# Casting part of the expert weights to bfloat16 in DRAM ahead of a mixture-of-experts stage

## What was changed

Of the 192 chunks of the routed experts, 106 are first cast by DMA from the float32 input to a bfloat16 tensor in DRAM: 42 of the 128 of gate and up (two or three of each round's 8) and all 64 of down. The casts are issued on GpSimd's queue, at most two under way: 6 during K and V, 75 during attention (5 in each pair from the first on), 3 in the last pair, 6 during the output projection, 16 during the shared expert's gate and up. GpSimd waits for all of them before the first load of an expert chunk. Loads of those 106 chunks read bfloat16. The rows of the slots are transposed three chunks after their gather is issued instead of one; the staging of the residual has four buffers instead of two, in `xlnT`'s place, and its first loads wait for the end of gate and up of the shared expert.

```diff
+XLATE = 3
+NU = 4
+
+
+CAST_PAIR = 5
+N_CAST = 6 + CAST_PAIR * (NPAIR - 1) + 3 + 6 + NC1
+
+N_CAST1 = N_CAST - NE * NC2
+CASTS = [(cc, ex) for cc in range(NC1) for ex in sorted((0, 4, 2, 6, 1, 5, 3, 7)[
+    :N_CAST1 * (cc + 1) // NC1 - N_CAST1 * cc // NC1])]
+CASTS += [(cc, ex) for cc in range(NC1, NC1 + NC2) for ex in range(NE)]
+assert len(CASTS) == N_CAST
...
+        self.d_cast = [dram(f"cast_dram{k}", [128, 4096], BF16) for k in range(N_CAST)]
...
-        self.stg = [at(f"stg{i}", [128, 1024], F32, W8 + 4 * KB * i) for i in range(2)]
+        self.stg = [at(f"stg{i}", [128, 1024], F32, R1 + 4 * KB * i) for i in range(NU)]
...
+    n_cast = 0
+
+    def cast():
+
+        nonlocal n_cast
+        cc, ex = CASTS[n_cast]
+        if n_cast >= 2:
+            e.wait_ge(S[f"cast{n_cast % 2}"], 16 * (n_cast // 2))
+        src = m.d_wgu[ex, cc] if cc < NC1 else m.d_wdn[ex, cc - NC1]
+        e.dma_start(out=m.d_cast[n_cast], in_=src).then_inc(S[f"cast{n_cast % 2}"], 16)
+        n_cast += 1
 
     for n in range(NBLK + 2):
         if n == 1:
@@ -245,6 +272,8 @@
         src = m.d_xbt[:, n * BT:(n + 1) * BT] if n < NBLK else m.d_xot[:, (n - NBLK) * BT:(n - NBLK + 1) * BT]
         e.dma_start(out=m.xring[(n + 1) % 3].rearrange("p (c t) -> p c t", c=NDC),
                     in_=src.rearrange("(c p) t -> p c t", p=128)).then_inc(S[f"x{(n + 1) % 3}"], 16)
+        if 3 <= n < 9:
+            cast()
     e.dma_start(out=m.rw_sb, in_=m.d_rw).then_inc(S["rwl"], 16)
 
     e.wait_ge(S["vp"], 4 * NBLK)
@@ -257,11 +286,19 @@
 
             e.wait_ge(S["sc"], 48 * 8)
             load_wo(e, m, S, 2)
+        if pair >= 1:
+
+            for j in range(CAST_PAIR):
+                e.wait_ge(S["sc"], 48 * (pair - 1) + 40 // CAST_PAIR * j + 1)
+                cast()
 
     e.wait_ge(S["qp"], 2 * NPAIR - 1)
     load_wo(e, m, S, 0)
     e.wait_ge(S["qp"], 2 * NPAIR)
     load_wo(e, m, S, 1)
+    for j in range(3):
+        e.wait_ge(S["sc"], 48 * (NPAIR - 1) + 8 * j + 1)
+        cast()
 
     e.wait_ge(S["cs"], 2 * NPAIR)
     load_wo(e, m, S, 3)
@@ -274,6 +311,9 @@
     e.wait_ge(S["sc"], 48 * NPAIR)
     shared(0)
     shared(1)
+    for i in range(6):
+        e.wait_ge(S["wm"], 4 * (i + 1))
+        cast()
 
     e.wait_ge(S["wm"], 32)
     for k in range(2, 8):
@@ -289,22 +329,31 @@
     e.wait_ge(S["slr"], 16)
     e.wait_ge(S["xls0"], 64)
     e.wait_ge(S["xls1"], 64)
+
+    for j in range(3):
+        e.wait_ge(S[f"x1s{j}"], (48, 48, 32)[j])
+
+    def rows(b):
+        if b >= 1:
+            e.wait_ge(S["tt"], 16 + 2 * b)
+        e.indirect_dma_start(m.xrow, None, m.d_xln,
+                             bass.IndirectOffsetOnAxis(ap=m.slot_sb[:, 2 * b:2 * b + 1], axis=0)
+                             ).then_inc(S["xr"], 16)
+
+    rows(0)
     for k in range(NC1):
-        if k < NSB:
-            if k >= 1:
-                e.wait_ge(S["tt"], 16 + 2 * k)
-            else:
-
-                for j in range(3):
-                    e.wait_ge(S[f"x1s{j}"], (48, 48, 32)[j])
-            e.indirect_dma_start(m.xrow, None, m.d_xln,
-                                 bass.IndirectOffsetOnAxis(ap=m.slot_sb[:, 2 * k:2 * k + 1], axis=0)
-                                 ).then_inc(S["xr"], 16)
 
         e.wait_ge(S["rwc"], 2 * (k + 1))
         shared(8 + k)
-
-
+        cast()
+        if 1 <= k - XLATE + 1 < NSB:
+            rows(k - XLATE + 1)
+    for b in range(NC1 - XLATE + 1, NSB):
+        rows(b)
+
+
+    e.wait_ge(S["cast0"], 16 * ((N_CAST + 1) // 2))
+    e.wait_ge(S["cast1"], 16 * (N_CAST // 2))
     for cc in range(NC1 + NC2):
         for ex in range(NE):
             if cc == 0:
@@ -312,7 +361,10 @@
             else:
 
                 e.wait_ge(S["bk"], NSB * (cc - 1) + ex + 8)
-            src = m.d_wgu[ex, cc] if cc < NC1 else m.d_wdn[ex, cc - NC1]
+            if (cc, ex) in CAST_AT:
+                src = m.d_cast[CAST_AT[cc, ex]]
+            else:
+                src = m.d_wgu[ex, cc] if cc < NC1 else m.d_wdn[ex, cc - NC1]
             e.dma_start(out=m.ring[ex], in_=src).then_inc(S[f"rg{ex}"], 16)
         if cc > NC1:
...
-    e.wait_ge(S["xls0"], 64)
-    e.wait_ge(S["xls1"], 64)
-    e.wait_ge(S["tt"], 16)
+
+    e.wait_ge(S["rwc"], 2 * NC1)
 
     def half_in(u):
-        e.dma_start(out=m.stg[u % 2], in_=m.d_x1[:, u * 1024:(u + 1) * 1024]).then_inc(S[f"ul{u % 2}"], 16)
-
-    half_in(0)
-    half_in(1)
+        e.dma_start(out=m.stg[u % NU], in_=m.d_x1[:, u * 1024:(u + 1) * 1024]).then_inc(S[f"ul{u % NU}"], 16)
+
+    for u in range(NU):
+        half_in(u)
     for u in range(16):
         e.wait_ge(S["da"], 4 * (u + 1))
-        e.dma_start(out=m.d_res[:, u * 1024:(u + 1) * 1024], in_=m.stg[u % 2]).then_inc(S[f"us{u % 2}"], 16)
-        if u + 2 < 16:
-            e.wait_ge(S[f"us{u % 2}"], 16 * (u // 2 + 1))
-            half_in(u + 2)
-
-    e.wait_ge(S["us0"], 128)
-    e.wait_ge(S["us1"], 128)
+        e.dma_start(out=m.d_res[:, u * 1024:(u + 1) * 1024], in_=m.stg[u % NU]).then_inc(S[f"us{u % NU}"], 16)
+        if u >= 1 and u + 3 < 16:
+
+            e.wait_ge(S[f"us{(u - 1) % NU}"], 16 * ((u - 1) // NU + 1))
+            half_in(u + 3)
+
+    for j in range(NU):
+        e.wait_ge(S[f"us{j}"], 64)
...
+    def turn_rows(b):
+
+        e.wait_ge(S["xr"], 16 * (b + 1))
+        turn(16 + 2 * b, m.xrow, 0)
+        turn(17 + 2 * b, m.xrow, 1)
+
     for k in range(NC1):
         e.wait_ge(S[f"rg{k % 8}"], 16 * (k // 8 + 1))
         w = m.ring[k % 8]
@@ -630,11 +688,8 @@
                 t = mm(m.ps_w[2 + th], w[:, c * 256 + 128:c * 256 + 256],
                        m.xlnT[:, c * NT + th * 512: c * NT + (th + 1) * 512], c == 0, c == NDC - 1)
             t.then_inc(S["rwc"], 1)
-        if k >= 1:
-
-            e.wait_ge(S["xr"], 16 * k)
-            turn(16 + 2 * (k - 1), m.xrow, 0)
-            turn(17 + 2 * (k - 1), m.xrow, 1)
+        if k >= XLATE:
+            turn_rows(k - XLATE)
     e.wait_ge(S["hh"], 2 * NC1)
     for q in range(NC2):
         k = NC1 + q
@@ -648,6 +703,8 @@
                 t = mm(m.ps_w[n % 4][:, 0:256], m.hsT[:, f * NT + i * 128: f * NT + (i + 1) * 128],
                        w[:, f * 256:(f + 1) * 256], f == 0, f == NC1 - 1)
             t.then_inc(S["dmm"], 1)
+        if NC1 + q - XLATE < NSB:
+            turn_rows(NC1 + q - XLATE)
...
+    def copy_rows(b):
+        e.wait_ge(S["tt"], 16 + 2 * b + 2)
+        e.copy(xs3[:, 8:16, b * 128:(b + 1) * 128], m.ps_t[1].rearrange("p (c t) -> p c t", c=8)
+               ).then_inc(S["xt1"], 1)
+
     for k in range(NC1):
         for th in range(2):
             n = 2 * k + th
@@ -809,11 +872,10 @@
             if n >= 2:
                 e.wait_ge(S["hh"], n - 1)
             e.activation(m.s1[th], m.ps_w[th], AF.Silu).then_inc(S["si"], 1)
-        if k >= 1:
-            b = k - 1
-            e.wait_ge(S["tt"], 16 + 2 * b + 2)
-            e.copy(xs3[:, 8:16, b * 128:(b + 1) * 128], m.ps_t[1].rearrange("p (c t) -> p c t", c=8)
-                   ).then_inc(S["xt1"], 1)
+        if k >= XLATE:
+            copy_rows(k - XLATE)
+    for b in range(NC1 - XLATE, NSB):
+        copy_rows(b)
...
+        if g == 0:
+
+            for j in range(NU):
+                e.wait_ge(S[f"us{j}"], 64)
...
     for n in range(64):
         u = n // 4
-        r = m.stg[u % 2][:, (n % 4) * 256:(n % 4 + 1) * 256]
+        r = m.stg[u % NU][:, (n % 4) * 256:(n % 4 + 1) * 256]
         if n % 4 == 0:
-            e.wait_ge(S[f"ul{u % 2}"], 16 * (u // 2 + 1))
+            e.wait_ge(S[f"ul{u % NU}"], 16 * (u // NU + 1))
         e.wait_ge(S["dmm"], n + 1)
         e.tensor_tensor(r, m.ps_w[n % 4][:, 0:256], r, ALU.add).then_inc(S["da"], 1)
+        if n % 8 == 7 and NC1 + n // 8 - XLATE < NSB:
+            copy_rows(NC1 + n // 8 - XLATE)
```

More of the change, by code:

```diff
@@ L30 @@
 NC2 = 8
+XLATE = 3
[7 more added lines that the diff above has]
+assert len(CASTS) == N_CAST
+CAST_AT = {c: k for k, c in enumerate(CASTS)}
 class Mem:
@@ L830, in copy_h_after @@
             copy_h(4 * (n // NSB) + b // 4)
-    e.wait_ge(S["us0"], 128)
-    e.wait_ge(S["us1"], 128)
+    e.wait_ge(S["xls0"], 64)
+    e.wait_ge(S["xls1"], 64)
     for n in range(NSB * NC1):
@@ L1058, in dve_program, with copy_rows @@
     xs3 = m.xsT.rearrange("p (c t) -> p c t", c=NDC)
+    def copy_rows(b):
+        e.wait_ge(S["tt"], 16 + 2 * b + 1)
+        e.tensor_copy(xs3[:, 0:8, b * 128:(b + 1) * 128], m.ps_t[0].rearrange("p (c t) -> p c t", c=8)
+                      ).then_inc(S["xt0"], 1)
     for k in range(NC1):
```

## The computation

```python
# x: [2, 4096, 2048] f32; 32 heads, 8 kv heads of 64; 8 experts, D = F = 2048
x = x + attention(layernorm(x)) @ Wo          # causal, rope
h = layernorm(x)
logits = h @ router_w
expert = argmax(logits); score = sigmoid(max(logits))
xs = h * score
for e in range(8):
    xe = where(expert == e, xs, 0)
    out += where(expert == e, (silu(xe @ gate_w[e]) * (xe @ up_w[e])) @ down_w[e], 0)
shared = silu(h @ shared_gate_w) * (h @ shared_up_w) @ shared_down_w
x = x + out + shared
```

## Where the time went without the edit

| | |
|---|---|
| time, median of 3 runs | 3124.65 us (3117.53 to 3157.9) |
| the profiled execution's own time | 3119.11 us |
| its span (slowest core; all cores 3067.7 to 3117.6) | 3117.6 us |
| PE busy | 2398.7 us (77%) |
| ACT busy | 971.4 us (31%) |
| DVE busy | 926.7 us (30%) |
| POOL busy | 223.9 us (7%) |
| q0 (GpSimd's DMA queue) | 284.75 MB, 54.5% of the 16 engines' span |
| q1 (SyncE's DMA queue) | 73.12 MB, 7.6% |
| chain that ended last | PE 49%, DMA 35%, ACT 7% |

### One profiled run, no edit

One profiled execution on the slowest core, in us unless ns is written; L12 is line 12 of the kernel. 1 busy time (PEld: TensorE's weight loads), 2 busy tenths in 40 slices (PEclk: granted clock), 3 DMA queues, 4 the chain that ended last, 5 costly groups with the idle time before them and its releaser, 6 DMA issues.

```text
span 3117.6 us, 45058 instructions; the slowest of 8 cores (3067.7 to 3117.6 us)
## 1 busy us (share of the span) xinstructions
PE 2398.7 (77%) x14050; PEld 1318.4 (42%) x14050; DVE 926.7 (30%) x1564; ACT 971.4 (31%) x1385; POOL 223.9 (7%) x340
## 2 busy tenths in 40 slices
PE   2999799999999889599987676676676766566654
PEld 1444323333333234244676454454454544444443
DVE  5666646665666554211111000000010100000000
ACT  2333378888888842111101111111111110000000
POOL 0000000000000000111000000000010000121111
PEclk8999999999999989799999787678788777766676
DMA  9354400000200354855576988979899899999997
GB/s 144 51 72 62 48 15 14 15 8 15 41 15 8 55 143 162 135 107 111 129 178 139 151 137 146 157 133 160 148 154 158 142 159 166 192 206 191 193 195 178
DMA packets 108961, 360.77 MB, mean 116 GB/s; under 512 B 12240, under 2 KB 67152, under 8 KB 78288
## 3 DMA queue, kind: packets, MB, share of 16 engines
q0 software_dynamic: 60544, 284.75, 54.5%
q1 hardware_dynamic: 48208, 73.12, 7.6%
HBM read 581.20 MB, written 45.11 MB: 201 GB/s over the span
## 4 chain that ended last, share of the span: by engine, by line
PE 49%; DMA 35%; ACT 7%; issue 6%; DVE 2%; another core or an unknown queue 1%; POOL 0%; ACTq 0%; DVEq 0%; POOLq 0%; SPq 0%
DMA places<-wgu_l 18%; PE ps_w L674 14%; DMA places<-wdn_l 12%; PE ps_w L430 11%; ACT pslot L769 6%; PE ps_sc L430 5%; PE ps_ca L430 4%; PE ps_v L430 4%; PE ps_q L430 3%; PE ps_cb L430 3%; PE ps_k L430 2%; DMA res_dram<-stg 1%; PE ps_ssq L430 1%; PE ps_sum L430 1%; DMA stg<-x_dram 1%
## 5 line engine op out<-in xcount | busy, mean ns | idle before, releaser
L674 PE MATMUL ps_w<-places,xsT 128*128 x3840 | 592.1, 314 | 276.0 <-DMA places<-wgu_l 257.9
L769 ACT ACTIVATE pslot<-ps_sc,consts_sb 128x1024 bf16<-128x1024 f32 (+15 forms) x768 | 615.7, 854 | 92.4 <-PE ps_sc L430 77.4
L674 PEld LDWEIGHTS ps_w<-places,xsT 128*128 128x128 bf16 x3840 | 419.8, 110 | 429.1 <-issue 310.0
L674 PE MATMUL ps_w<-places,hT 128*128 x1920 | 328.4, 346 | 211.3 <-DMA places<-wdn_l 186.9
L839 ACT ACTIVATE sl<-ps_w,slot_sb 128x128 f32<-128x128 f32 x240 | 88.2, 368 | 905.6 <-PE ps_w L674 905.6
L674 PEld LDWEIGHTS ps_w<-places,hT 128*128 128x128 bf16 x1920 | 232.3, 121 | 307.2 <-issue 239.5
L1086 DVE SCALAR_TENSOR_TENSOR h<-ps_w,slot_sb,sl 128x128 bf16<-128x128 f32 x240 | 84.1, 350 | 805.0 <-ACT sl L839 805.0
L430 PE MATMUL ps_sc<-qslot,k_sb 64*128 64x512 bf16 (+15 forms) x1536 | 254.3, 325 | 33.2 <-ACT pslot L769 27.5
L430 PE MATMUL ps_ca<-pslot,v_sb 128*128 128x512 bf16 (+15 forms) x768 | 247.9, 326 | 26.6 <-DVE pslot L980 24.3
L430 PE MATMUL ps_cb<-pslot,v_sb 128*128 128x512 bf16 (+15 forms) x768 | 241.1, 318 | 0.0
L430 PE MATMUL ps_w<-xlnT,places 128*128 128x512 bf16 x1024 | 225.2, 381 | 0.0
(11 more groups left out here) (127 smaller groups left out, 1935.3 us busy)
## 6 DMA issues: line engine op xcount, KB each, us to landing
places<-wgu_l POOLq DMA_DIRECT2D x128, 1024.0 KB, 23.4
places<-wdn_l POOLq DMA_DIRECT2D x64, 1024.0 KB, 28.0
places<-sgu_l POOLq DMA_DIRECT2D x16, 1024.0 KB, 11.4
yc_dram<-yst SPq DMA_DIRECT2D x24, 640.0 KB, 37.4
xown<-xbt POOLq DMA_DIRECT2D x5, 2048.0 KB, 19.6
wqslab<-wq_l POOLq DMA_DIRECT2D x16, 512.0 KB, 6.1
wo_sb<-wo_l POOLq DMA_DIRECT2D x4, 2048.0 KB, 15.9
xt<-xtok SPq DMA_DIRECT2D x8, 1024.0 KB, 5.7
```

Of the source, the lines that this page charges most:

```text
L674: t = e.add_instruction(mybir.InstMatmult(name=e.bass.get_next_instruction_name(), ins=[w, x], outs=[out], start_tensor_calc=c == 0, stop_ ...
L769: e.activation(m.pslot[n_ex % NP].rearrange("p (h q) -> p h q", h=2)[:, :, lo:512], m.ps_sc[n_ex % 2].rearrange("p (h q) -> p h q", h=2)[: ...
```

## Timing with the edit

New time over old: 0.9593, so faster.

The change took 2992.2 us (median of 4 runs, 2972.68 to 3001.47) beside 3121.09 us (3107.57 to 3157.9) for the kernel before: ratio 0.9593, 95% interval 0.9517 to 0.9668, so 4.1% faster. Some executions are slow, with the granted clock of one die lower, and the ratios here leave them out: one of the four of the kernel before (3157.9 us) and one of the four with the slab ahead (3003.33 us). The profiled execution has a span of 2982.0 us (core 4).

A forecast was written before the change was run, and what follows sets the result against it. The prediction took the routed experts to be paced by their DMA loads: 3125 us, less 130 in gate and up and 155 in down, plus 45 for the casts' costs, gives 2885 us, within 2780 to 3010.

The forecast's parts named there:

- The main cause of the gain: Routed experts: loads set the pace; each of 106 bfloat16 chunks saves 3.1 us, 130 us in gate and up.
- The limit in down: Routed experts' down: 198 us of DMA saved, but a round nears TensorE's own 31 us, so 155 us counted.
- the price of a cast from DRAM to DRAM: Mostly attention: 6.2 us per cast, 31 us per 46 us pair, so the casts fit.
- a few us late: Attention: the slab load behind the fifth cast comes late by a few us, within the 45 us of costs.
- 45 us for everything ahead of the experts: Slab delay, fuller DMA in shared gate and up, wait for all casts and later residual loads: 45 us together.
- The late casts: Shared expert's gate and up: DMA share rises from 0.56 to about 0.98, its cost within the 45 us.
- The strongest way to the other side: Attention: casts cost 12.4 us, pairs 65 instead of 46 us, growth 285 us, total 3150; slower by over 2%: 0.07.

The follow-up runs named there:

- the slab ahead: The change with each pair's Wq slab issued one pair earlier, before the five casts in its way, nothing else moved: 2947.78 us, ratio 0.947 to the kernel before.

## Looking back

### Why the prediction was right in direction and nearly twice too hopeful in size

The forecast was 2885 us, 240 us less; the kernel took 2992.2 us, 129 us less than before (0.9593, interval 0.9517 to 0.9668). Two errors partly cancelled, and that was luck. The stages ahead of the routed experts cost 173 us more than forecast (218 instead of 45), and the routed experts gained 68 us more (353 instead of 285).

**The main cause of the gain, right.** The routed experts were paced by the DMA of their weight chunks, and a chunk read as bfloat16 takes half the DMA time. The two stages fell from 886 + 562 to 745 + 350 us, 353 us less. With all casts made but the float32 read as before they took 886.1 + 562.3 us: nothing else of the change makes them faster. The forecast price was 3.1 us saved per chunk; 141 us over 42 chunks of gate and up is 3.4, and 212 us over 64 of down is 3.3.

**The limit in down, mis-sized through the cut of the stage.** The forecast took a round of down as 64 us, saw it shrink toward TensorE's own 31 us, and so held back 43 of 198 us. TensorE's own time was forecast well: it was busy for 32 us of a round afterwards. But down had taken 562 us, not the 516 us of the window that began 46 us late, so a round was 70 us. It fell to 43.7 us, close to the forecast's own 45, and the full saving had room: 212 us, not 155. What TensorE waited for in down, before and after:

```profile
PE ps_w L674 <- DMA places<-wdn_l: 186.9, 55, 5.1
```

```profile
PE ps_w L731 <- DMA places<-cast_dram: 35.0, 24, 2.7
```

Part of the saving is clock: PEclk in down rose from 0.70 to 0.92 of 2.4 GHz as the waits shrank, and the same 1920 matmuls were busy for 256.5 instead of 328.4 us. With float32 reads the clock stood at 0.70 again. The Trainium skill, "TensorE: Matmul & The Clock Gate", "Part 1: The HAM clock gate", says that the default state is throttled and that activity releases the throttle; the trace agrees, with 0.70 where the engine waited most and 0.92 where it waited less.

**The step that failed: the price of a cast from DRAM to DRAM.** The forecast took 6.2 us, the price of a load that casts on its way to SBUF, so that five casts and a slab (the 0.5 MB of query weights that a pair of heads needs, 3.1 us) would be 34 us of work in a pair of 46 us. The transfers already there were few: a share of 0.12 over attention, 0.07 in the pair that the forecast read. With the slab issued early and five casts per pair, the queue was full (share 1.00) and moved 45.58 MB in 400 us, 114 GB/s instead of 169. A pair then took 51.1 us, which leaves 9.6 us for a cast. This is the price in a full queue: with four casts per pair the shortest landed 7.9 us after its issue. So a price per cast, added up, was not enough; what the full queue moves sets the limit. Cutting the copies into packets of half the size left bytes, share and attention's length where they were. Written to SBUF instead, in quarters with at most one cast under way, the casts of attention fitted beneath it, and the queue moved 52.63 MB in 400 us. This points to the write to DRAM as the cause; that run changed the pieces and the number under way too, so the write alone isn't shown.

An estimate by bytes of DRAM touched: a cast load reads 2 bytes for each written, 2 x 169 = 338 GB/s; a bfloat16 transfer 1 x 334; the full queue, with 40 casts that read 2 and write 1, 8 slabs and a 2.1 MB load that read 2, 346 GB/s. The Trainium skill, "HBM Reference", "Specifications (TRN2)", gives about 358 GB/s per core when both cores of a domain stream, and the three numbers lie just below that. Two rows don't fit a fixed limit: the casts to SBUF touched 2 x 141 = 282 GB/s at share 0.93, and a cast that lands in 7.9 us touches 398. No run tested the reading by itself.

**The slab "a few us late" and 45 us for everything ahead of the experts.** The stages ahead grew by 218 us in the profile, attention by 124. Two causes of about one size, taken away one after the other:
- Order. The slab for the next pair was issued behind the pair's fifth cast, about 12 us ahead of its use, and landed 19 us after its issue; TensorE waited 14 times, 110 us. With the slab issued one pair earlier and nothing else moved, attention fell from 855 to 792 us and the kernel took 2947.8 us.
- Capacity. With the slab early and five casts, the DMA share of attention was 1.00. With four casts attention took 731.0 us, as without any, and the kernel took 2918.8 us. Four casts with the slab late were not run, so how the two add up in the other order is open.

The waits cost clock as well: PEclk in attention was 0.96 before, 0.88 in the change and 0.96 again with the slab early and four casts, and TensorE's busy time 661, 682 and 663 us.

**The late casts were the other loss.** The forecast saw the DMA share of the shared expert's gate and up rise to 0.98 (measured: 0.88) and priced it at little. But token tiles, row gatherings and chunk loads then arrive late, and GpSimd, which issues them all, stands in a wait for a cast. Without the 22 casts behind attention the output projection and the shared expert took 513 us instead of 630, gate and up of the routed experts 72 us more, and the kernel 2926.8 us. These 22 cost more than they return (117 against 72 us).

**The strongest way to the other side** was a cast of 12.4 us that stretches attention by 285 us. Its mechanism, a cast in DRAM dearer than a cast load, was there in part: 9.6 us in a full queue, and 124 us of growth, half of which was the order of issue and not the price. (By the forecast's own numbers that way led to 2885 + 285 = 3170 us, not 3150.)

### What to carry to other kernels

Work moved under a compute stage has to be priced in that stage: take what a full queue of this kind of transfer moves on all cores at once, not the rate of another kind, compare the stage's bytes with its length, and leave room for the transfers already there. With the slab issued early, four casts per pair were free in attention and the fifth was not. A small transfer that the next step waits for is issued ahead of the bulk on its queue, and the engine that issues it must not stand in a wait for the bulk. Ask for each piece moved whether its new place costs more than it saves at the old one. And cut stages at their first instruction: a window 46 us late gave down a limit that it didn't have.

### What the runs showed of the hardware

- On all 8 cores, a full queue of DMAs that cast float32 to bfloat16 within DRAM (share 1.00, two under way) moved 114 GB/s written, slabs included; loads that cast on their way to SBUF moved 118.40 MB in 800 us at share 0.87 in the kernel before, 148 GB/s, or 169 by share. A cast landed in 18.8 us in the median there, and in 9.5 us with four casts per pair (7.9 us at the shortest, 133 GB/s).
- The DMA share isn't a measure of room. In 400 us of attention 45.58 MB went at share 1.00 and 43.00 MB at 0.71 (0.66 to 0.82 over the eight cores): 29% less share, 6% fewer bytes. The share tells how long packets were under way, and casts that overlap take longer each.
- TensorE's granted clock in down rose from 0.70 to 0.92 once its waits for DMA shrank, and its busy time there fell by 72 us with it, for the same instructions.
